# A new beginning for a two-stage recurrent kernel, and its output summed in rows

## The diff under test

x of block 0 is loaded in four steps and then twelve, with the transfers of W0 between them and split over two queues; y of block 0 is done on the same two parts. The warm-up passes read the first half of xs, which is float32, in place of a float16 tile. VectorE's, ScalarE's and TensorE's order of work before the first window is new, and six of the twelve passes of y of block 1's first quarter move into the first window. tanh is written to rows that stay (in the space of W0); VectorE turns x1 into rows (in the space of xs0), and GpSimd adds the two in rows, ready for the store. The first quarter of the next block's x1 is turned in the last step of a window. The last step is one sum on VectorE.

```diff
+FIRST = [(0, QT), (QT, STEPS)]
...
-        warm = sb("warm", [128, 512], F16)
...
-        h_r = sb("h_r", [128, 2, 128])
         h_t = sb("h_t", [128, STEPS, NC, B])
-        o_t = sb("o_t", [128, 2, QT * 128])
-        o_last = sb("o_last", [128, 128])
...
+        def h_rows(q):
+            return w0_sb[:, q]
+
+        def x1_rows(q):
+            return cols(xs0[:, q])
...
-                sp.wait_ge(o_turned, NQ * m + q + 1)
+                sp.wait_ge(o_summed, NQ * m + q + 1)
...
-            for half in range(2):
-                at = HALF * half
+            def load_first(i):
+                a, b = FIRST[i]
                 for j in range(NJ):
-                    sp.dma_start(x_in[G * j:G * j + G, 0, at:at + HALF],
-                                 x_rows[j][:, at:at + HALF, :]).then_inc(x_half[half], DMA)
+                    sp.dma_start(x_in[G * j:G * j + G, 0, a:b], x_rows[j][:, a:b, :]).then_inc(x_first[i], DMA)
+
+            load_first(0)
+            for j in range(NJ // 2):
+                sp.dma_start(w0_sb[G * j:G * j + G], weight_rows(w0)[j]).then_inc(w0_in, DMA)
+            load_first(1)
             sp.wait_ge(bias_clear, 1)
             sp.dma_start(bias_r[0:128:G, :], bias.rearrange("(j c) -> j c", j=NJ)).then_inc(bias_in, DMA)
 
-            sp.wait_ge(x_half[0], NJ * DMA)
+            sp.wait_ge(w0_in, NJ * DMA)
             load(1)
-            sp.wait_ge(x_half[1], NJ * DMA)
+            sp.wait_ge(x_first[1], NJ * DMA)
...
-            for j in range(NJ):
+            for j in range(NJ // 2, NJ):
...
+                if t % QT == 0:
+                    after(act, o_summed, NQ * (n - 1) + t // QT + 1)
+                row = 128 * (t % QT)
                 for at in range(0, 128, PW):
-                    nc.scalar.activation(h_r[:, t % 2, at:at + PW], z[t % 2][:, at:at + PW], ACT.Tanh).then_inc(h_done, 1)
+                    nc.scalar.activation(h_rows(t // QT)[:, row + at:row + at + PW], z[t % 2][:, at:at + PW], ACT.Tanh).then_inc(h_done, 1)
...
+            add_bias(0, 0)
             xs_high(1, 0)
             xs_high(1, 1)
-            add_bias(0, 0)
             add_bias(0, 1)
+            add_bias(0, 2)
             xs_high(1, 2)
-            add_bias(0, 2)
+            add_bias(0, 3)
             xs_high(1, 3)
-            add_bias(0, 3)
...
-            nc.gpsimd.memset(warm[:, :], 0.0).then_inc(warm_clear, 1)
+            nc.gpsimd.memset(xs[:, 0], 0.0).then_inc(warm_clear, 1)
...
             def sum_out(m, q):
-                pool.wait_ge(h_turned, PARTS * (STEPS * m + QT * q + QT + 1))
-                after(pool, o_turned, NQ * m + q - 1)
-                nc.gpsimd.tensor_tensor(
-                    o_t[:, q % 2].rearrange("p (t c b) -> p c t b", t=QT, c=NC),
-                    h_t[:, QT * q:QT * q + QT].rearrange("p t c b -> p c t b"),
-                    x1_t[:, m % 2, :, QT * q:QT * q + QT, :], ALU.add).then_inc(o_summed, 1)
+
+                size = 128 * (QT - 1 if (m, q) == (NB - 1, NQ - 1) else QT)
+                pool.wait_ge(h_done, PARTS * (STEPS * m + QT * q + size // 128))
+                pool.wait_ge(x1_turned, NQ * m + q + 1)
+                after(pool, o_stored[q], NJ * DMA * m)
+                nc.gpsimd.tensor_tensor(o_r[:, q].rearrange("p t c -> p (t c)")[:, 0:size], h_rows(q)[:, 0:size],
+                                        x1_rows(q)[:, 0:size], ALU.add).then_inc(o_summed, 1)
...
+            def max_quarter(m, q):
+                if q == 0:
+                    wait_loaded(dve, m)
+                    dve.wait_ge(xtop_folded, m - 1)
+                nc.vector.tensor_reduce(xmax[:, QT * q:QT * q + QT], x_in[:, m % NX, QT * q:QT * q + QT], AXIS.X, ALU.max,
...
-            def turn_out(m, q):
-                dve.wait_ge(o_summed, NQ * m + q + 1)
-                after(dve, o_stored[q], NJ * DMA * m)
-                nc.vector.transpose(o_r[:, q].rearrange("p t c -> p (t c)"), o_t[:, q % 2]).then_inc(o_turned, 1)
+            def turn_x1(m, q):
+                dve.wait_ge(x1_done, NC * m + NC)
+                after(dve, o_summed, NQ * (m - 1) + q + 1)
+                nc.vector.transpose(x1_rows(q).rearrange("p (t c) -> p t c", t=QT),
+                                    x1_t[:, m % 2, :, QT * q:QT * q + QT, :].rearrange("p c t b -> p t c b")
+                                    ).then_inc(x1_turned, 1)
...
                     if live(ahead) and t in (1, 3, 5, 7):
                         turn_x(ahead, t // 2)
-                    if t == 8 and live(n - 1):
-                        turn_out(n - 1, 3)
-                    if t in (9, 10):
-                        turn_out(n, t - 9)
-                    if t == (15 if live(nxt) else 13):
-                        turn_out(n, 2)
+                    if n == 0 and t == 1:
+                        turn_x1(0, 0)
+                    if t in (8, 9, 10):
+                        turn_x1(n, t - 7)
+                    if t == 15 and live(nxt):
+                        turn_x1(nxt, 0)
                     if live(nxt) and t in (11, 12, 13, 14):
                         turn_xwb(nxt, t - 11)
+
+                    if n == 0 and t < NQ - 1:
+                        max_quarter(2, t + 1)
                     if live(ahead):
-                        if t == 0:
+                        if n == 0 and t == 2:
+                            top_fold(ahead)
+                        if t == (3 if n == 0 else 0):
...
             turn_x(0, 0)
-            turn_x(0, 1)
             for c in range(NC):
                 scale_x0(0, c)
-            for k in range(NC):
-                top_w0(k)
+            top_w0(0)
+            for q in range(1, NQ):
+                turn_x(0, q)
+            for c in range(NC):
+                scale_x0(1, c)
             dve.wait_ge(dem_summed, 1)
             nc.vector.tensor_scalar(dem_s[:, :], sum_ps[:, 0:128], EPS, None, ALU.add).then_inc(dem_step, 1)
-            top_turn(0, 2, wtop_step, 1 + NC)
-            turn_x(0, 2)
-            top_groups(0, 2, wtop_step, 2 + NC)
-            turn_x(0, 3)
-            for c in range(NC):
-                scale_x0(1, c)
+            top_w0(1)
...
+            top_w0(2)
+            dve.wait_ge(dem_step, 7)
+            scale_y(0, 0)
+            top_w0(3)
+            scale_y(0, 1)
+            top_turn(0, 2, wtop_step, 1 + NC)
+            top_groups(0, 2, wtop_step, 2 + NC)
+            scale_y(0, 2)
+            max_block(1)
             w_held(0, 2, wtop_step, 1)
+            top_fold(1)
             w_power(0, 2, wtop_step, 4 + NC)
+            scale_y(0, 3)
             w_up(0, 2, wtop_step, 5 + NC)
-            dve.wait_ge(dem_step, 7)
+            top_spread(1)
+            dve.wait_ge(w_up_done, 1)
+            nc.vector.tensor_scalar(ys_n[:, :, :].rearrange("p c b -> p (c b)"), ys_flat, wup[:, 1:2],
+                                    2.0 ** -(W_UP + 1), ALU.mult, ALU.mult).then_inc(ys_done, 1)
+            top_done(1)
             nc.vector.tensor_scalar(dem_n[:, :, :].rearrange("p c b -> p (c b)"),
                                     dem[:, :, :].rearrange("p c b -> p (c b)"), wp[:, 0:1], wp[:, 1:2],
                                     ALU.mult, ALU.mult).then_inc(dem_step, 1)
-            dve.wait_ge(w_up_done, 1)
-            nc.vector.tensor_scalar(ys_n[:, :, :].rearrange("p c b -> p (c b)"), ys_flat, wup[:, 1:2],
-                                    2.0 ** -(W_UP + 1), ALU.mult, ALU.mult).then_inc(ys_done, 1)
-            max_block(1)
-            scale_y(0, 0)
-            top_fold(1)
-            scale_y(0, 1)
-            top_spread(1)
-            scale_y(0, 2)
-            top_done(1)
-            scale_y(0, 3)
+            dve.wait_ge(bias_in, DMA)
+            nc.vector.transpose(bias_t[:, :, :].rearrange("p c b -> p (c b)"), bias_r[:, :]).then_inc(bias_done, 1)
             turn_x(1, 0)
+            turn_x(1, 1)
             top_hold(1)
...
+            turn_xwb(0, 0)
             dve.wait_ge(dem_step, 8)
             dem_scale(1)
+            turn_xwb(0, 1)
             top_wx()
             top_turn(2, 3, wxtop_step, 1)
             top_groups(2, 3, wxtop_step, 2)
-            turn_xwb(0, 0)
+            turn_xwb(0, 2)
+            turn_xwb(0, 3)
+            seed(0, 0)
             w_held(2, 3, wxtop_step, 2)
             w_power(2, 3, wxtop_step, 4)
             w_up(2, 3, wxtop_step, 5)
-            turn_xwb(0, 1)
             xw_down_of(1)
-            turn_xwb(0, 2)
-            turn_xwb(0, 3)
-            seed(0, 0)
-            max_block(2)
-            top_fold(2)
+            max_quarter(2, 0)
             for n in range(NB):
                 window(n)
-            sum_step(NB - 1, STEPS - 1, o_last[:, :])
-            dve.wait_ge(o_last_step, 2)
-            nc.vector.transpose(o_r[:, NQ - 1, QT - 1], o_last[:, :]).then_inc(o_last_step, 1)
+            dve.wait_ge(h_done, PARTS * STEPS * NB)
+            dve.wait_ge(o_stored[NQ - 1], NJ * DMA * (NB - 1))
+            last = 128 * (QT - 1)
```

(143 more changed lines are left out.)

13 lines of the change are left out of this document (removed).

## What the kernel has to compute

```python
# x (32, 512, 512), cond (32, 512), W0, Wx, Wh (512, 512), bias (512,), all float32
ys = cond / sqrt(512)
d = rsqrt(einsum('bi,io->bo', ys * ys, W0 * W0) + 1e-8)
x1 = x + einsum('bsi,io->bso', x * ys[:, None, :], W0) * d[:, None, :]
xw = einsum('ntd,dh->nth', x1, Wx) + bias
h = cond
for t in range(512):
    h = tanh(xw[:, t] + h @ Wh)
    out[:, t] = x1[:, t] + h
```

## Where the time went without the edit

| what | value |
|---|---|
| median of 3 runs | 1157.79 us (1157.16 to 1158.02) |
| the profiled execution | 1157.98 us, span 1156.0 us |
| TensorE busy | 1141.1 us (99%) |
| VectorE, ScalarE, GpSimd busy | 729.1 us (63%), 506.3 us (44%), 770.0 us (67%) |
| TensorE busy and granted clock, 0 to 10 us | 4.81 us, 0.95 |
| the same, 10 to 20 us | 8.06 us, 0.71 |
| granted clock from 9 to 15 us | 0.50 in each microsecond, 0.63 from 15 to 16 us, then 1.00 |
| start of the first chain of the first window | 47.40 us |
| idle time before all chains (L886, TensorE) | 2.2 us |

### One profiled run, no edit

One profiled execution on the slowest core, in us unless ns is written; L12 is line 12 of the kernel. 1 busy time (PEld: TensorE's weight loads), 2 busy tenths in 40 slices (PEclk: granted clock), 3 DMA queues, 4 the chain that ended last, 5 costly groups with the idle time before them and its releaser, 6 DMA issues. The chain is left out here.

```text
span 1156.0 us, 65953 instructions
## 1 busy us (share of the span) xinstructions
PE 1141.1 (99%) x29092; PEld 907.9 (79%) x29092; DVE 729.1 (63%) x2834; ACT 506.3 (44%) x1545; POOL 770.0 (67%) x637
## 2 busy tenths in 40 slices
PE   7999999999999999999999999999999999999998
PEld 4578888888888888888888888888888888888875
DVE  6766666666666666666666666666666666665543
ACT  2444444445444445444445444445444445444431
POOL 1687666777666777667777667777667777667731
PEclk8999999999999999999999999999999999999999
DMA  9412222222222222222222222222222222211111
GB/s 202 77 49 68 60 60 71 69 61 65 63 56 72 69 55 71 61 58 72 70 58 67 63 54 73 68 57 72 60 56 73 70 59 68 60 29 40 40 40 48
DMA packets 148909, 74.60 MB, mean 65 GB/s; under 512 B 15884, under 2 KB 147088, under 8 KB 148624
## 3 DMA queue, kind: packets, MB, share of 16 engines
q1 hardware_dynamic: 147672, 69.16, 24.8%
q10 hardware_dynamic: 952, 1.23, 0.4%
HBM read 36.77 MB, written 33.55 MB: 61 GB/s over the span
## 5 line engine op out<-in xcount | busy, mean ns | idle before, releaser
L886 PE MATMUL z<-wh_sb,h_t 128*32 128x128 f32 x16384 | 555.0, 273 | 2.2 <-DVE h_t L626 1.0
L886 PEld LDWEIGHTS z<-wh_sb,h_t 128*32 128x32 f32 x16384 | 494.3, 110 | 74.5 <-issue 9.3
L626 DVE STREAM_TRANSPOSE h_t<-h_r 128x64 f32<-128x64 f32 x1024 | 190.3, 224 | 406.8 <-ACT h_r L313 406.7
L313 ACT ACTIVATE h_r<-z 128x64 f32<-128x64 f32 x1024 | 173.6, 221 | 581.0 <-PE z L886 577.7
L404 POOL TENSOR_TENSOR x_lo<-x_s,x_hi 128x512 f16<-128x512 f32 x124 | 144.4, 1165 | 179.4 <-ACT x_s L330 179.4
L400 POOL TENSOR_TENSOR x_t<-yd,x_t 128x512 f32<-128x512 f32 x128 | 163.7, 1279 | 111.5 <-DVE yd L570 111.4
L810 PE MATMUL y_ps<-xs_hi,w_hi 128*32 128x512 f16 x2176 | 225.1, 379 | 0.0
L421 POOL TENSOR_TENSOR o_t<-h_t,x_t 128x512 f32<-128x512 f32 x127 | 161.7, 1285 | 76.4 <-DVE h_t L626 67.9
L810 PE MATMUL xw_ps<-x_hi,wx_hi 128*32 128x512 f16 x1984 | 211.5, 379 | 0.0
L810 PE MATMUL xw_ps<-x_hi,wx_lo 128*32 128x512 f16 x1984 | 211.5, 379 | 0.0
L810 PE MATMUL xw_ps<-x_lo,wx_hi 128*32 128x512 f16 x1984 | 211.5, 379 | 0.0
(11 more groups left out here) (87 smaller groups left out, 889.9 us busy)
## 6 DMA issues: line engine op xcount, KB each, us to landing
out_dram<-o_r SPq DMA_DIRECT2D x508, 64.0 KB, 1.8
x_in<-in_x_dram SPq DMA_DIRECT2D x448, 64.0 KB, 2.3
x_in<-in_x_dram SPq DMA_DIRECT2D x12, 256.0 KB, 6.9
x_in<-in_x_dram SPq DMA_DIRECT2D x8, 128.0 KB, 6.7
w_sb<-in_L_cond_weight_dram ACTq DMA_DIRECT2D x4, 256.0 KB, 6.6
wx_sb<-in_L_cond_Wx_dram SPq DMA_DIRECT2D x4, 256.0 KB, 7.4
wh_sb<-in_L_cond_Wh_dram SPq DMA_DIRECT2D x4, 256.0 KB, 6.4
out_dram<-o_r SPq DMA_DIRECT2D x3, 48.0 KB
```

Of the source, the lines that this page charges most:

```text
L313: nc.scalar.activation(h_r[:, t % 2, at:at + PW], z[t % 2][:, at:at + PW], ACT.Tanh).then_inc(h_done, 1)
L626: nc.vector.transpose(h_t[:, t, PC * part:PC * part + PC].rearrange("p c b -> p (c b)"), h_r[:, t % 2, PW * part:PW * part + PW]).then_inc ...
L886: mm = nc.tensor.matmul(z[t % 2][G * j:G * j + G, 0:128], h_t[:, (t - 1) % STEPS, k], wh_sb[:, k, 128 * j:128 * j + 128], start=False, sto ...
```

## Forecast, written ahead of the run

The prediction took TensorE, 99% busy, to bound the kernel, so only beginning and tail could pay: 1157.8 - 0.2 (beginning) - 0.6 (tail) = 1157.0 us, range 1155.1 to 1158.6 us.

## Measured

New time over old: 1.0065, so slower.

| what | before | after |
|---|---|---|
| median | 1157.79 us (1157.16 to 1158.02) | 1165.22 us (1164.72 to 1165.62) |
| span of the profiled execution | 1156.01 us | 1162.63 us |
| TensorE busy | 1141.1 us | 1148.9 us |
| start of the first chain of window 0 | 47.40 us | 49.09 us |
| start of the first chain of window 1 | 82.59 us | 90.27 us |

The kernel became slower: 1.0065 times the time of before, 95% interval 1.0053 to 1.0078, 7.4 us by the medians. The starts of the chains tell where. From window 1 to window 30 the two kernels take the same 1006.83 us. The whole loss lies ahead of window 1: 1.69 us before the first chain, and 5.99 us more in window 0, which took 41.18 us instead of 35.19. Later 0.42 us came back by the last chain and 0.64 us in the tail: 1.69 + 5.99 - 0.42 - 0.64 = 6.6 us, the difference of the spans.

A forecast was written before the change was run, and what follows sets the result against it.

The forecast's parts named there:

- the price of the six passes of y: First window: step 0 owes it six more passes of y, counted as 1.3 us.
- the new waits of the first chain: Before the first chain: it waits for VectorE, which has the 2.27 us maximum over Wx first; new waits estimated at 0.9 us.
- my sum: Whole kernel: 1157.8 us less 0.2 us for the beginning and 0.6 us for the tail, 1157.0 us.
- the 1.07 us wait of TensorE: Beginning: TensorE's wait before the row at 41.34 us in the old profile, 1.07 us, should go.
- VectorE's three maxima in the first window: First window: its first steps also get three maxima of 0.6 us on VectorE.
- My strongest way to the other side: First chain and first window's steps: VectorE's new order holds them about 2 us more, 1159.0 us; slower given 0.09.
- The rival: The strongest way to the other side: VectorE's new order costs about 2 us, 1159.0 us; slower given 0.09.
- The warm-up in float32: Beginning: twelve float32 passes last about 12.4 us, y starts at 13.8 us at full clock, nothing won or lost.
- the earlier W0: Beginning: the new transfers should bring W0 some 2.5 us earlier.
- The steady part: Steady steps of 2.17 us: TensorE sets the pace, so the output summed in rows does not change it.
- the tail: End of last tanh to last store: 0.99 us before, about 0.4 with one sum left; 0.6 us saved.

## Review

### Why the prediction was wrong

I forecast 1157.0 us, 0.8 us less than before, and the kernel took 1165.22 us, 7.4 us more than before. The step that failed is the price of the six passes of y that the change moves into the first window. I counted them as their own length, 1.3 us, because TensorE fills that window and whatever it owes it pays later. A second step failed beside it: the new waits of the first chain, which I put at 0.9 us. By the traces the first window took 4.7 us more than I had it (5.99 instead of 1.3), and the first chain started about 3.2 us later than I had it (1.69 us later than before, where my sum made it some 1.5 earlier: 0.2 saved and 1.3 moved behind it).

**The main cause is the move of the six passes.** With nothing but this move made in the old kernel the time rose from 1157.60 to 1162.72 us; with nothing but this move undone in the new kernel the time fell from 1165.22 to 1160.11 us. Both ways it is worth 5.1 us by the medians. The fill of the first window is exactly full: 96 passes in 16 steps of six. Six more at its front put every later one a step back, xw with them. ScalarE adds the bias to xw at fixed places between two tanhs, in the order of its program. It now waited for xw there, 0.98, 0.42 and 2.59 us in the profiled execution. The tanhs behind the first and the last of these waits were late, and the next chain needs them; the wait of 0.42 us cost nothing. Steps 11 and 14 of that window took 3.09 and 3.74 us instead of 2.17, and the six passes themselves made the last one 3.46 us long. In two traces at the full clock, one with the passes moved (and GpSimd held for a while before the window) and one without, the first window differs by 4.46 us (40.93 and 36.47 us): 1.30 us of passes and 3.16 us of stalls. The passes were the smaller part. Of the 5.1 us by the medians in the new kernel some tenths may belong to a pause of TensorE, told below, that only some executions have.

**The wait of the first chain for VectorE was seen but too small.** I reckoned that the 1.07 us wait of TensorE would go and about 0.9 us of new waits come. Measured ahead of the first chain were 2.62 and 1.26 us, and the chain started 1.69 us later than before, not earlier. One piece is in the four VectorE instructions that make the low parts of W0: 4.79 us before, 6.77 us after, unchanged in form. In the old kernel ScalarE, which stood in wait for the turned bias, kept GpSimd idle beside the last of them, and the first had begun before GpSimd; now GpSimd worked beside all four. With GpSimd held idle beside the last two they took 4.81 us, and the first chain started 1.49 us earlier than in a kernel without the hold (it did twelve passes of y ahead of the window instead of six, but its first chain too waited for its seed). The Trainium skill, in "SBUF — State Buffer", section "SBUF: two separate sides", says that VectorE and GpSimd share one pair of ports as an exclusive lock, taken by a GpSimd instruction, by a VectorE instruction in a two-port mode, and by one with two SBUF inputs beside a GpSimd instruction that reads SBUF, each for its whole length. The trace agrees that they hold each other up: a low part took 0.74 us alone and 1.65 to 1.80 us beside GpSimd. It doesn't agree on the size: one after the other the two would take 1.9 to 2.0 us a pair (0.74 and 1.16 to 1.29 us alone), and where they alternated low parts started 1.58 to 1.72 us apart.

The other piece is a pause of TensorE in the middle of y, about 1.4 us by when VectorE gets the third quarter (27.39 us in the profiled execution, 25.90 us in one without the pause, whose y started 0.13 us earlier). The profile names no cause, and it comes in some executions and not in others. One thing goes with it in the five traces of the new beginning. In the three that have it a transfer of 16 KB on the instruction queue starts at 21.9 to 22.4 us, and TensorE goes on 1.4 to 1.6 us after its end; in the two that don't, that transfer starts at 20.3 and 20.4 us. This points at the loading of instructions, but no run changed it, so what the pause is stays open.

**ScalarE's work ahead of the first tanh was missed.** In the new order the scale of Wx is computed only after the seed of the first chain. Four ScalarE instructions on Wx of 0.6 us each need it and stand ahead of the first tanh, so step 0 took 3.51 us even at the full clock, 1.2 us more than before. That they are what holds it is read from ScalarE's timeline, in which the tanh starts as the fourth ends; the attempt to move them behind the tanh made the kernel slower (1162.07 instead of 1160.11 us), since the work then delayed later tanhs, and its profiled execution ran the first chain and its fill at the low clock; it does not settle what that place alone costs.

**VectorE's three maxima in the first window were not what cost.** My strongest way to the other side was that VectorE's new order, with them and the turns of x and x1, would hold the first chain and the first window by 2 us, for 1159.0 us. With them in place and the six passes put back the window lost 1.28 us, of which 1.21 are the late first tanh. The rival was right in place and direction. For the first chain VectorE was the engine, though by its low parts beside GpSimd; for the window it was not, and the size was far too small.

**What held.** The warm-up in float32: I said twelve passes would last 12.4 us and y start at 13.8 us at full clock, with nothing won from the earlier W0. They lasted 12.07 us, y started at 13.23 us, and the granted clock was 1.00 from 10 to 20 us, where it had been 0.71. W0 itself came about 1.1 us earlier, not 2.5, which did not matter behind the warm-up. The steady part did not move (1006.83 us from window 1 to window 30 in both), and the tail gave 0.64 us where I had said 0.6. The 0.42 us of the last window were not in my sum. With the output in rows and the old beginning the kernel took 1157.12 us against 1157.97 us beside it, a ratio of 0.9994 (0.9985 to 1.0004): no loss, and no gain that this measurement can tell from none.

The sum for the profiled executions: 1.69 us before the first chain; in window 0 1.47 in step 0, 2.49 in steps 11 and 14, 1.30 of passes, 0.73 in small stalls; less 0.42 and 0.64 at the end; 6.6 us.

### What to carry to other kernels

Work moved into a full pipeline can cost more than its length, here 5.1 us for 1.3: it shifts what stands behind it, and an engine that takes that product at a fixed place in its program then waits, with all that it has still to do. Before moving it, look for the consumer's slack. In the old kernel the list of waits hinted at it: ScalarE waited for xw 31 times in the windows behind the first, 13.5 us in all, and those waits held up no chain. So the product arrived with nothing to spare, and of a delay of one step, 2.17 us, 1.57 us reached the next chain. And when an order change removes a wait of one engine, ask who was kept quiet by it: GpSimd's idle time was what let two of VectorE's four instructions run in 0.75 us.

### What the runs showed of the hardware

A VectorE instruction with two SBUF tensors (128x512, float16 from float32) took 0.74 us with GpSimd idle and 1.65 to 1.80 us beside GpSimd's tensor_tensor. GpSimd's own took 1.16 to 1.29 us alone, and 1.61 to 1.74 us beside it. A small one can wait for the whole of its neighbour:

```profile
31.23 1.28 POOL L413 TENSOR_TENSOR x_t<-yd,x_t 128x512 f32<-128x512 f32 x1 [1.78 <-DVE yd L584]
...
31.26 1.33 DVE L768 TENSOR_SCALAR ys_n<-ys,wup 128x128 f32<-128x128 f32 x1
```

The same instruction on VectorE took 0.28 us in the kernel before, where GpSimd was idle; here it ended 0.08 us after GpSimd's. TensorE's granted clock fell to 0.50 after idle stretches of 2.62 and 1.26 us ahead of the first chain, and stayed there until about 52.3 us, 3.2 us after the engine started again. With waits of 0.97, 0.28 and 0.88 us it stayed at 1.00 in the profiled execution of the kernel with the whole quarter ahead, and with waits of 0.96, 0.28 and 0.89 us it fell to 0.50, at 48.5 us, in that of the kernel with ScalarE's work moved behind the first tanh. So the idle time ahead of the chain alone does not tell whether the clock falls.
